# Another written order on every engine, products that nobody reads, and one scale per block in the rounding

### What does this kernel compute?

```python
h = _layernorm(x) * (1 + ca) + sa
# mixer: a router scores the rows, 128 of 256 are taken per batch (in order of position)
tok = h[selected]
n1 = _ln(tok); u, res = split(n1 @ m_in_w); u = u * conv_w + conv_b
y = u * (Bv.sum(-1) * Cv) * silu(res);  tok = tok + y @ m_out_w
n2 = _ln(tok); gate = top2(softmax(n2 @ moe_r_w + moe_r_b))        # 8 experts
tok = tok + sum_e gate[e] * (gelu(n2 @ w1[e] + b1[e]) @ w2[e] + b2[e])
x = x + ga * scatter(h, selected, tok * softmax(selected scores))
# feed-forward, both operands of each product rounded per block of 16 values
h = _layernorm(x) * (1 + cb) + sb
def fp4_quant_dequant(x):
    scale = max(max(abs(xb)) / 6, 1e-12); xn = xb / scale
    return GRID[searchsorted(MID, abs(xn))] * sign(xn) * scale   # grid 0 .5 1 1.5 2 3 4 6
x = x + gb * fp4_linear(silu(fp4_linear(h, w_gate)) * fp4_linear(h, w_up), w_down)
```

### Which lines change?

Three things are changed. The four lists are written anew. The list of PE has a new kind of step, `spare.N.M`: N products of two constants (a bf16 matrix of ones and the 512-column `lower`) into an `up_ps` bank before the first `up` or after the last `gelu` of it; nobody reads them. In a rounding, the scale that is multiplied back now also gives the reciprocal, so the second small instruction is gone, and the product by the reciprocal becomes a scalar_tensor_tensor with a constant factor; the sign that the two scales had between them moves into `rounded`.

```diff
 PE_ORDER = """
-modh.0.0-1 mod.0.0-1 hT.0.0 hr.0.0 srow.0.0 scol.0.0 place.0.0 hT.1.0 hr.1.0 perm.0.0-1 srow.1.0 scol.1.0 n1.0.0
+modh.0.0-1 mod.0.0-1 spare.9.0 hT.0.0 spare.3.1 hr.0.0 spare.2.2 srow.0.0 spare.4.3 scol.0.0 spare.16.4 hT.1.0
+place.0.0 hr.1.0 spare.2.5 srow.1.0 perm.0.0-1 scol.1.0 spare.19.6 n1.0.0 spare.1.7 place.1.0 inproj.0.0-3
...
+dn.4.1 gu.6.0 hqT.5.0 spare.6.12 dn.5.0 h2T.7.0 spare.1.13 gu.7.0 spare.14.14 hqT.6.0 spare.4.15 dn.6.0
+spare.1.16 hqT.7.0 spare.3.17 dn.7.0
...
-            "hqT": width_of(a) if kind == "hqT" else 0}.get(kind, 0 if kind in ("up", "down") else 1)
+            "hqT": width_of(a) if kind == "hqT" else 0}.get(kind, 0 if kind in ("up", "down", "spare") else 1)
...
                 link(V.tensor_reduce(q_am[:, 0:n], v(src), AX_X, ALU.max, apply_absolute_value=True))
-                link(V.tensor_scalar(sc[:, 0:n], q_am[:, 0:n], -factor / 6.0, -1e-12, ALU.mult, ALU.min))
-                link(V.tensor_scalar(q_am[:, 0:n], q_am[:, 0:n], (1.0 + 2.0 ** -22) / 6.0, 1e-12 / factor,
-                                     ALU.mult, ALU.max))
-                link(V.reciprocal(q_ri[:, 0:n], q_am[:, 0:n]))
-                V.tensor_tensor(v(qa[:, k % 2, 0:n * BLK]), v(src), q_ri[:, 0:n].unsqueeze(2).broadcast_to([P, n, BLK]),
-                                ALU.mult).then_inc(qa_ready, 1)
+                link(V.tensor_scalar(sc[:, 0:n], q_am[:, 0:n], factor / 6.0, 1e-12, ALU.mult, ALU.max))
+                link(V.reciprocal(q_ri[:, 0:n], sc[:, 0:n]))
+
+                V.scalar_tensor_tensor(v(qa[:, k % 2, 0:n * BLK]), v(src), factor * (1.0 - 2.0 ** -22),
+                                       q_ri[:, 0:n].unsqueeze(2).broadcast_to([P, n, BLK]), ALU.mult, ALU.mult
+                                       ).then_inc(qa_ready, 1)
...
-                link(V.scalar_tensor_tensor(t, big, 1.5 * 2.0 ** 22, t, ALU.max, ALU.add))
+                link(V.scalar_tensor_tensor(t, big, 1.5 * 2.0 ** 22, t, ALU.max, ALU.subtract))
...
+                if kind == "spare":
+
+                    pe.wait_ge(consts, 1)
+                    for _ in range(a):
+                        mm(up_ps[1][:], ones_b[:], lower[:].rearrange("p h s -> p (h s)"))
+                    continue
```

More of the change, by code:

```diff
@@ L73 @@
-gu.7.0 hqT.6.0 dn.6.0 hqT.7.0 dn.7.0
+modh.0.0-1 mod.0.0-1 spare.9.0 hT.0.0 spare.3.1 hr.0.0 spare.2.2 srow.0.0 spare.4.3 scol.0.0 spare.16.4 hT.1.0
+place.0.0 hr.1.0 spare.2.5 srow.1.0 perm.0.0-1 scol.1.0 spare.19.6 n1.0.0 spare.1.7 place.1.0 inproj.0.0-3
+spare.9.8 mix.0.0 attn.0.0 hT.2.0 perm.1.0-1 spare.1.9 hT.2.1 n2.0.0 spare.2.10 hr.2.0 logits.0.0 up.0.0-1
+srow.2.0 n1.1.0 up.0.2 down.0.0-1 up.0.3-4 gateT.0.0 inproj.1.0 up.0.5 bias2.0.0 up.0.6-7 down.0.2-3 scol.2.0
+inproj.1.1 down.0.4-5 up.0.8-9 inproj.1.2-3 down.0.6-7 up.0.10 down.0.8 mix.1.0 up.0.11 down.0.9 place.2.0
@@ new lines @@
+attn.1.0 up.0.12-13 down.0.10-11 up.0.14-15 n2.1.0 perm.2.0-1 up.1.0 logits.1.0 up.1.1 down.0.12-13 perm.2.2
+soft.0.0 perm.2.3 down.0.14 up.1.2 n1.2.0 up.1.3 down.0.15 inproj.2.0-1 gateT.1.0 down.1.0-1 bias2.1.0
+inproj.2.2-3 soft.1.0 mix.2.0 attn.2.0 up.1.4-5 soft.2.0 up.1.6 down.1.2 up.1.7 down.1.3 n2.2.0 h2T.0.0
+wqT.0.0-1 up.1.8-9 logits.2.0 down.1.4-5 gu.0.0 down.1.6-7 up.1.10-11 gateT.2.0 down.1.8 up.1.12 bias2.2.0
+up.1.13 gu.0.1 h2T.1.0 down.1.9 gu.1.0 down.1.10 up.1.14-15 down.1.11 h2T.2.0 wqT.0.2 gu.1.1 down.1.12-13
```

64 lines of the change are left out of this document (35 added, 29 removed).

### What does the profiler show before the change?

How to read it: one execution, slowest core, us unless ns; L and a number is a source line. 1 busy time by engine, 2 the same in 40 slices (tenths; PEclk the granted TensorE clock), 3 DMA queues, 4 the chain that set the end, 5 groups by cost and what they waited for, 6 DMA issues and landing times.

```text
span 268.6 us, 4421 instructions
## 1 busy us (share of the span) xinstructions
PE 222.0 (83%) x1392; PEld 185.0 (69%) x1392; DVE 201.5 (75%) x661; ACT 128.3 (48%) x337; POOL 77.6 (29%) x97
## 2 busy tenths in 40 slices
...
GB/s 176 180 304 380 220 173 2 2 20 22 29 12 1 0 2 10 20 32 22 21 0 2 0 2 21 0 22 0 0 2 1 2 0 1 2 29 10 39 10 10
DMA packets 9077, 11.98 MB, mean 45 GB/s; under 512 B 1160, under 2 KB 5208, under 8 KB 9056
## 3 DMA queue, kind: packets, MB, share of 16 engines
...
q0 software_dynamic: 1024, 2.10, 2.5%
...
## 4 chain that ended last, share of the span: by engine, by line
DVE 42%; PE 39%; issue 11%; ACT 4%; DMA 1%; POOL 1%; SPq 0%; DVEq 0%; ACTq 0%; POOLq 0%
PE aux_ps L1002 13%; PE down_ps L1002 12%; PE up_ps L1002 11%; DVE q_am L709 4%; DVE acc L923 4%; PE aux_ps L1005 3%; DVE qa L722 3%; DVE hh L979 3%; DVE hh L975 2%; DVE q_ri L713 2%; DVE qa L714 2%; DVE perm_m L793 2%; DVE ffa L947 2%; DVE hx L772 2%; DVE stats L679 1%
## 5 line engine op out<-in xcount | busy, mean ns | idle before, releaser
L618 ACT ACTIVATE h1T<-up_ps,par 128x256 f32<-128x256 f32 (+1 forms) x160 | 57.4, 429 | 54.9 <-PE down_ps L1002 38.8
L1002 PE MATMUL down_ps<-w_s,h1T 128*128 128x128 f32 x512 | 68.7, 282 | 10.4 <-DVE acc L923 6.6
L1002 PEld LDWEIGHTS down_ps<-w_s,h1T 128*128 128x128 f32 x512 | 64.2, 195 | 18.1 <-issue 16.5
L1002 PE MATMUL up_ps<-n2T,w_s 128*128 128x256 f32 (+1 forms) x320 | 67.7, 349 | 2.5 <-ACT h1T L618 2.4
L1002 PEld LDWEIGHTS up_ps<-n2T,w_s 128*128 128x128 f32 x320 | 50.3, 194 | 10.0 <-issue 6.0
L923 DVE SCALAR_TENSOR_TENSOR acc<-down_ps,gate,acc 128x128 f32<-128x128 f32 x64 | 20.1, 345 | 22.7 <-PE down_ps L1002 19.6
L442 POOL TENSOR_TENSOR rstd<-veps,half_pow 128x2 f32<-128x2 f32 (+3 forms) x17 | 15.1, 887 | 69.9 <-DVE veps L684 69.8
L467 POOL DMA_INDIRECT xp<-x_dram,row_ix x16 | 16.2, 1015 | 26.1 <-DVE row_ix L832 23.1
L1002 PE MATMUL aux_ps<-w_guT,h2T 128*128 128x352 f32 x64 | 22.7, 481 | 0.4 <-ACT h2T L644 0.4
L448 POOL TENSOR_TENSOR hq<-qa,q_sc 128x704 f32<-128x704 f32 (+1 forms) x9 | 11.9, 1324 | 33.9 <-DVE qa L723 23.9
L514 ACT ACTIVATE qb<-qa 128x704 f32<-128x704 f32 (+5 forms) x20 | 11.3, 571 | 17.0 <-DVE qa L714 16.9
...
## 6 DMA issues: line engine op xcount, KB each, us to landing
...
```

The costliest lines, as they stand in the source:

```text
L618: last = A.activation(h1T[:, m % 2, hc, 0:n], up_ps[j % UP_BANKS][:, h * n:(h + 1) * n], ACT.Gelu, bias=col("moe_b1", e * HC + hc))
L1002: return nc.tensor.matmul(o, lhsT=l, rhs=r, start=start, stop=stop)
```

### How long did it take before?

| | |
|---|---|
| median of 3 runs | 270.97 us (268.69 to 271.7) |
| the profiled execution | 270.65 us, span 268.6 us |
| PE busy | 222.0 us, 83% |
| DVE busy | 201.5 us, 75% |
| ACT busy | 128.3 us, 48% |
| POOL busy | 77.6 us, 29% |
| the chain that ended last | DVE 42%, PE 39%, issue 11%, ACT 4% |
| mean granted clock of PE | 0.903 of 2.4 GHz; it stands at 1.2 or 2.4 GHz |

### What did the forecast say?

VectorE and TensorE were taken to bound the middle stages (TensorE alone the third) and chains the first and last; -8.9 - 5.2 + 3.9 - 0.4 - 2.2 = -12.8, giving 257.9 us, range 248 to 267.

### Did it help?

Faster: a run takes 5.2% less time than it did.

The changed kernel takes 256.84 us (median of 10 runs, 254.03 to 257.62) against 270.59 us for the kernel before on the same chip: a ratio of 0.948, interval 0.943 to 0.953.

A forecast was written before the change was run, and what follows sets the result against it.

The forecast's parts named there:

- the ends of chunks 2 and 4: Signs of a right forecast: chunk 2's last update of the expert sum near 185 us, chunk 4's near 233.
- Stage 1: Span start to first expert update's end, 62.43 us: -8.9 from steps moved behind it (3.0), shorter waits (5.5), rounding (0.4).
- The waits: VectorE's waits in the first stretch, for tanh, placement products and scores' column: 2.8 + 2.5 + 1.0 us, taken as 5.5.
- (3): Rival: spare products cost 0.49 us each and stand in the way, or the clock stays low; 272.6 us, chance 0.07.
- (4): Rival: the new order has no net worth, only rounding and tail gain; 267 to 271 us, chance 0.06.
- Stage 2: From there to chunk 1's last update, 97.61 us, VectorE and TensorE nearly full: 92.4, -5.2, as work moves out.
- The lower end: VectorE's figure for the stretch to chunk 1's last update: 77.2 us busy plus 14.3 idle, 91.5 us.
- Stage 3: From chunk 1's to chunk 2's last update, 35.15 us, TensorE full: +3.9 for product steps that come in.
- Stage 4: From chunk 2's to chunk 4's last update, 48.00 us: -0.4 on VectorE; TensorE's 3.3 us more covered by idle time.
- Stage 5: Tail after chunk 4's last update, 25.41 us, order and chain unchanged: -2.2, rounding 1.1 and last products at full clock 1.1.
- Rival (1): The order is better than allowed: a third of the 20 us kept idle goes, 6 us; 252 us, chance 0.18.
- Rival (2): The gain is given back on a nearly full TensorE, where any late expert update stops it; 266.4 us, chance 0.17.

The follow-up runs named there:

- e9: The changed kernel with each group of spare products doubled, 196 in all; 271.02 us, ratio 1.006 to the kernel before.
- e3: The kernel before in its old written order, with the new rounding and the same 98 spare products; 263.09 us, ratio 0.980.
- e1: The changed kernel without its 98 spare products, new order and new rounding kept; 260.81 us, ratio 0.971 to the kernel before.
- e2: The kernel before in its old written order, with only the new rounding and no spare products; 265.03 us, ratio 0.984.
- e6: The changed kernel with three gu steps doing each of their two products twice, more TensorE work meant for stage 3; 258.79 us, ratio 0.957.
- e4: The changed kernel with the old rounding put back, new order and spare products kept; 258.62 us, ratio 0.964 to the kernel before.
- e7: The changed kernel with one extra small VectorE instruction in each of the 20 rounding calls; 258.50 us, ratio 0.958 to the kernel before.
- e10: The changed kernel with three GpSimd steps ahead of output steps and, on VectorE, acc.0.6 ahead of fin.2.0; 253.75 us, ratio 0.939.

### Why the prediction came out as it did

The forecast was -12.8 us on the span, 257.9 us; by the medians it is -13.75. It rests on five terms, of which three came out near, and two missed by 3.9 and 2.2 us in opposite directions; that they cancel to 1.7 us is luck. Of the signs named, the ends of chunks 2 and 4 missed (179.57 for 185, 227.38 for 233), which is stage 3's miss and what stages 1 and 2 gained beyond their terms.

**Stage 1, -8.9; measured -9.5.** First gelu at 44.10 (44 to 46), first update ended at 52.95 (by 55). The waits gave 5.7 us for the 5.5 taken, but part of that is the clock's. Rivals (3) and (4) fell: the spares fit at 0.234 us, and of the doubled ones (136 x 0.235 = 32.0 us) all but 12.9 fit into stage 1 (e9), so 19.1 us, where the forecast had 20.1; the new order is worth 8.9 us in stage 1 with the spares in both (e3 to the change). What was under-sized is the clock: I had granted it only a share of the 2.5 us wait, from one low microsecond at 0.81, where the whole stretch of 10 to 45 us was at 0.66; without the spares 3.9 of the 9.5 us are lost (e1). Four transposes take 0.62 us in the changed kernel at 19.99 where e1 takes 1.08 at 19.71. That goes against the rule in the Trainium skill (TensorE: Matmul & The Clock Gate, Part 4: PE-mode transpose) that the full clock does not engage for transposes, which the prediction set aside.

**Stage 2, -5.2; measured -6.1.** The lower end, 91.5, came out, by 1.1 us less work and 1.1 more idle time than counted: VectorE was forecast at 77.2 us busy with 14.3 idle and has 76.11 with 15.4. TensorE, the upper end, was counted at 90.5 us and has 86.62. By e2 and e3 the order alone gives 2.1 of it; 4.1 came in the old order with the new rounding, of which 1.2 is less VectorE work and the rest, 2.8 us, is in keeping with the clock, 0.97 in the stage before (half speed from about 73 to 80 us) and 1.00 in e2, which has no spares. That part then comes from where the two executions lost their clock, not from the order or the rounding.

**Stage 3, +3.9; measured 0.0. This step failed.** The reason given (TensorE is full, so each step that comes in lengthens it) is right: e6 shows 2.37 us for 2.38. The count was wrong. I cut TensorE's order behind the product that the last update waits for, as if the engine stood there. It runs ahead. The timelines at the cut, of before (160.04) and of after (144.45):

```profile
158.34 1.06 PE L1002 MATMUL down_ps<-w_s,h1T 128*128 128x128 f32 x8
159.24 1.03 PE L1002 MATMUL up_ps<-n2T,w_s 128*128 128x256 f32 x4
160.19 2.02 PE L1002 MATMUL down_ps<-w_s,h1T 128*128 128x128 f32 x16
```

```profile
140.02 1.89 PE L1004 MATMUL up_ps<-n2T,w_s 128*128 128x256 f32 x8
141.75 1.35 PE L1004 MATMUL aux_ps<-w_guT,h2T 128*128 128x352 f32 x4
142.93 1.03 PE L1004 MATMUL up_ps<-n2T,w_s 128*128 128x256 f32 x4
144.60 2.02 PE L1004 MATMUL down_ps<-w_s,h1T 128*128 128x128 f32 x16 [0.64 <-DVE acc L925]
```

Before, TensorE had done one product step past the update's own products (up.2.3). After, it had done up.2.2 to up.2.4 and gu.2.0 and stood waiting. Two up and one gu more, 2 x 0.87 + 1.19 = 2.9 us of the 3.9, were thus done in stage 2, which has 4.9 us in which TensorE is idle. At the end of the stage it stood at the same place in both, in gu.3.1. Of the other 1.0 us, busy time in stage 3 shows 0.46, and its idle time fell by as much, from 1.61 to 1.12; the last half a microsecond is not accounted for. VectorE's part held: 24.99 us busy (24.3 forecast) in a stage of unchanged length, which is why the deferred units cost nothing there.

**Stage 4, -0.4; measured -0.2.** Six calls gave 1.3 us (e4, e7) and the work that came in took 1.1 (e3 to the change); TensorE's new 3.3 us were covered, as said (1.85 us more busy, no longer).

**Stage 5, -2.2; measured 0.0. This step failed too.** The half that hung on the clock is right: spares give 1.1 us in either order (e2 to e3, e1 to the change), 1.1 forecast. The rounding gave 0.2 to 0.7 (before to e2; the change to e4 and e7) for 1.1: the instruction of 641 ns had been stretched beside GpSimd's scaling, and removing it left its neighbour there, at 0.76 us. The pairs, VectorE's instruction and GpSimd's beside it, before and after:

```profile
254.67 0.64 DVE L711 TENSOR_SCALAR q_am<-q_am 128x22 f32<-128x22 f32 x1
254.46 0.81 POOL L448 TENSOR_TENSOR hq<-qa,q_sc 128x352 f32<-128x352 f32 x1
...
239.85 0.76 DVE L712 TENSOR_SCALAR q_sc<-q_am 128x22 f32<-128x22 f32 x1
239.76 0.79 POOL L450 TENSOR_TENSOR hq<-qa,q_sc 128x352 f32<-128x352 f32 x1
```

And "the order is the same, so its chain stays" was wrong. VectorE's and TensorE's order is the same in the tail, but what stands ahead of it is not: GpSimd's list has the scaling hqs.5 ahead of out.4 now, and VectorE's ends yo.4.0 0.8 us ahead of the last update's end where it was 7.7, so the output of unit 4 comes late enough to hold the last rstd. That costs 1.2 us (e3 to the change), and e10 gives it back.

**The rounding as a whole:** 0.21 us a call in stage 4, as forecast, the wide product at no cost (892 and 891 ns), there are 20 fewer VectorE instructions (661 to 641), and the whole time gives 4.4 us.

Rival (1), 252 us, did not come by its own path: of the 20.3 us of idle time that it named in stages 2 and 4, 19.4 went on (15.4 on VectorE, 4.0 on TensorE). Rival (2) did not occur.
